# Reordering the chain from batch norm to the first attention scores in an eight-core audio-tower kernel

## The chip, the cores and the metric

The kernel runs as one program on all 8 cores of one Trainium2 chip, each core with its own share of the batch. The metric is device time in microseconds (us) of the slowest core. The engines of a core are named as in the profile: PE (TensorE matmuls), PEld (its weight loads), DVE (VectorE), ACT (ScalarE), POOL (GpSimd) and SP (SyncE, which issues most of the DMA).

## What is computed

A convolution over time with relu and a batch norm over the whole batch, then one attention layer with low-rank query and key/value projections, then a mixture of 8 experts of which every token uses 2. Cut to the part that the change touches:

```python
h = relu(einsum('btf,of->bto', xc, W) + b)
mean, var = h.mean((0, 1)), h.var((0, 1))                  # over all 32 batches
h = (h - mean) * rsqrt(var + EPS) * gamma + beta
x = layernorm(h)                                           # per token
cq, ckv = layernorm(x @ W_dq), layernorm(x @ W_dkv)        # per token, widths 64 and 85
q = concat(cq @ W_uq, rope(cq @ W_qr)); k = concat(ckv @ W_uk, rope(x @ W_kr)); v = ckv @ W_uv
scores = mask(q @ k.T * scale)                             # 252 tokens a batch, 8 heads
h = h + softmax(scores) @ v @ W_o.T
h = h + moe(layernorm(h))                                  # 8 experts, top 2
```

## The kernel before

Every core computes the convolution of all 32 batches, for the batch-norm statistics, and then keeps its own four batches of 252 tokens (two tiles of 126). Each engine has a hand-written program; semaphores alone connect them, and each engine runs its instructions strictly in the order in which they are written. There is no scheduler and no planner.

The stretch that matters here lies between about 27 and 55 us of the span:

- **Batch norm** (DVE, L683 to L700) ends in two columns, scale and shift, announced by `s_bn`.
- **High and low parts.** float32 products are done as three matmuls of reduced-precision pieces (`three`). So the normalised `h` (L900 on DVE for batch 0, L387 on POOL for batches 1 to 3) is split: `hs_hi` by ACT (L452), `hs_lo` as the difference, by DVE for batch 0 (L904) and by POOL for the others (L391).
- **Token statistics.** `stat(g)` on PE puts, per tile of tokens, 278 columns into a PSUM bank (the centred tokens, and the two low-rank projections). Their squares are summed per token: for batch 0 by one ACT square (L457) and three DVE reductions (`token_sums`, L708), for the others by ACT squares that sum as they go (`square_sums`, L464). `token_var(g)` (DVE, four small instructions, L716 to L720), a square root on ACT (`token_root`, L470) and `token_rstd(g)` (DVE, L728 and L654 to L656) follow. g is 0 for batch 0, 1 for batch 1, and 2 for batches 2 and 3 together.
- **Projection.** `project(b)` on PE (L1012 to L1014, 448 columns), then `scale(b)` on DVE (L743 to L757), which ends in `v_ones`.
- **Slots and stack.** `rotate(b)` on POOL (L360, L363) applies the rotary position; `slots_high(b)` on ACT (L480, L485) and `slots_low(b)` on DVE (L767) make the high and low parts; `to_stack(b, k)` on PE (L1093) transposes them, k = 0 for the key side and k = 1 for the query side; `move_stack(b, k)` copies one tile on ACT (L492) and one on DVE (L774); then `score(b, k)` on PE (L1117 and later).
- **Fillers.** `keep_warm(n, bank)` on PE (L1037) issues n matmuls of zeros. Nine stand ahead of `stat(0)`, three ahead of `project(0)`, eight ahead of `to_stack(0, 0)` behind a wait for `v_ones`, twelve between the first two scores.
- **Expert weights on POOL.** `split_weights(k)`, k = 0 to 7, makes the high and low parts of an eighth of the first expert matrix (L350 a cast, L352 a subtraction, both from SBUF to SBUF). They stand between the other POOL steps; the first use of their result is the first expert (`up(0)`), far behind.

`project(2)`, the projection of batch 2, waits for both `move_stack(1, 1)`, and on DVE that copy stands behind `token_var(2)`.

Of the kernel before, what the change touches and what calls it, by code (L numbers as in the profile page):

```python
# [6 lines left out]
F32 = mybir.dt.float32  # L7
# [73 lines left out]
def build(nc, A, out):  # L81
    ctx = ExitStack()
    with ctx:
# [214 lines left out]
        def _(pool):  # L298
# [83 lines left out]

            for k in range(2):
                split_weights(k)

            pool.wait_ge(s_bn, CONV_CH + 2)
            pool.tensor_scalar(group(h, 1), group(relu_own, 1), vecs[:, 8:9], vecs[:, 9:10], ALU.mult, ALU.add)\  # L387
                .then_inc(s_normed1, 1)
            pool.wait_ge(s_normed1, 1)
            pool.wait_ge(s_hs_hi, 2)  # L390
            pool.tensor_tensor(group(hs_lo, 1), group(h, 1), group(hs_hi, 1).bitcast(F32), ALU.subtract)\  # L391
                .then_inc(s_hs_lo1, 1)
            split_weights(2)
            pool.wait_ge(s_token, 16)
            rotate(0)
            for k in range(3, 6):
                split_weights(k)
            rotate(1)
            for k in range(6, W_PIECES):
                split_weights(k)  # L400
            pool.wait_ge(s_ffn_in, 16)
# [4 lines left out]
            pool.tensor_copy(be2_two[:, 0:2 * EXPERTS].rearrange("p (a e) -> p a e", a=2),  # L406
                             be2.rearrange("p (a e) -> p a e", a=1).to_broadcast([D, 2, EXPERTS])).then_inc(s_be2, 1)
            for i in range(1, B):
                if i >= 2:
                    causal(i - 2, (2,))  # L410
                if i + 1 < B:
                    rotate(i + 1)
                causal(i - 1, (0, 1))
# [8 lines left out]
        def _(act):  # L422
# [27 lines left out]
            act.wait_ge(s_bn, CONV_CH + 2)  # L450
            for g in range(len(GROUPS)):
                act.activation(group(hs_hi, g), group(relu_own, g), ACT.Identity, scale=vecs[:, 8:9],  # L452
                               bias=vecs[:, 9:10]).then_inc(s_hs_hi, 1)
            def square(g):
                act.wait_ge(s_stat, g + 1)
                tiles = stat_tiles(g)
                act.activation(squares[:, tiles, :], ps[0:TILE, tiles, 0:STAT_W], ACT.Square).then_inc(s_square, 1)  # L457

            def square_sums(b):

                act.wait_ge(s_stat, b + 1 if b < 2 else 3)
                for j in (2 * b, 2 * b + 1):
                    for k, (at, n) in enumerate(((0, D), (D, Q_PROJ), (D + Q_PROJ, KV_PROJ))):
                        act.activation(squares[:, j, at:at + n], ps[0:TILE, j, at:at + n], ACT.Square,  # L464
                                       accum_out=sums[:, k, j:j + 1]).then_inc(s_square, 1)
# [6 lines left out]
            def slots_high(b):  # L472

                x, sl = x_tok[b % 2], slots[b % 2]
                act.wait_ge(s_rope, b + 1)
                act.wait_ge(s_x, 4 * (b + 1))
                wait(act, s_tr, 4 * (b - 1))
                if b == 0:
                    act.wait_ge(s_pool_c, 3 + 4 + B)
                act.activation(sl[:, :, :, :, 0:DQ].rearrange("p t s h d -> p (t s h) d"),  # L480
                               x[:, :, :, :, :].rearrange("p t s h d -> p (t s h) d"), ACT.Identity)\
                    .then_inc(s_slot_hi, 1)
                for side in range(2):
                    at = DQ * (1 + side)
                    act.activation(sl[:, :, side, :, at:at + DQ], x[:, :, side, :, :], ACT.Identity)\  # L485
                        .then_inc(s_slot_hi, 1)
# [60 lines left out]

            square(0)
            token_root(0)
# [92 lines left out]
        def _(dve):  # L642
# [59 lines left out]

            def token_sums(g):

                dve.wait_ge(s_square, g + 1)
                tiles = stat_tiles(g)
                for k, (at, n) in enumerate(((0, D), (D, Q_PROJ), (D + Q_PROJ, KV_PROJ))):
                    V.tensor_reduce(sums[:, k, tiles], squares[:, tiles, at:at + n], AX.X, ALU.add).then_inc(s_prep, 1)  # L708
                count[s_prep] += 3

            def token_var(g):
                dve.wait_ge(s_prep, count[s_prep])
                dve.wait_ge(s_square, (1, 7, 19)[g])
# [48 lines left out]
            def slots_low(b):  # L762

                dve.wait_ge(s_slot_hi, 3 * b + 1)
                for side in range(2):
                    at = DQ * (2 - side)
# [65 lines left out]
            def router(c, ops):  # L832
# [69 lines left out]
            dve.wait_ge(s_normed, 1)  # L902
            dve.wait_ge(s_hs_hi, 1)
            V.tensor_tensor(group(hs_lo, 0), group(h, 0), group(hs_hi, 0).bitcast(F32), ALU.subtract)\  # L904
                .then_inc(s_hs_lo, 1)
            dve.wait_ge(s_fold_hi, 2)
# [4 lines left out]
            V.tensor_copy(v_bias[:, :], bank(7, D, 1, 300)).then_inc(s_fold_lo, 1)  # L911
            token_sums(0)
            token_var(0)
            token_rstd(0)
            scale(0)
            token_var(1)
            slots_low(0)
            move_stack(0, 0)
            token_rstd(1)
            move_stack(0, 1)  # L920
            for i in range(B - 1):
# [85 lines left out]
        def _(pe):  # L1007
# [48 lines left out]
            def stat(g):  # L1056

                pe.wait_ge((s_hs_lo, s_hs_lo1, s_hs_lo1)[g], 1)
                pe.wait_ge(s_fold_lo, 4 if g == 0 else 7)
                tiles = stat_tiles(g)  # L1060
# [3 lines left out]
                last.then_inc(s_stat, 1)  # L1064

            def project(b):

                if b < 2:
                    pe.wait_ge(s_square, (1, 13)[b])
                    pe.wait_ge(s_fold_lo, 7)  # L1070
# [8 lines left out]
            def to_stack(b, k):  # L1079

                if b >= 1:
                    pe.wait_ge(s_tr_act, 2 * b + k)
                elif k == 1:
                    pe.wait_ge(s_square, 7)
                pe.wait_ge(s_slot_hi, 3 * b + 3)
                pe.wait_ge(s_slot_lo, 2 * b + 2)
                pe.wait_ge(s_v, b + 1)
# [190 lines left out]
            pe.wait_ge(s_relu, CONV_CH)  # L1278
            stat(0)
            keep_warm(3, M0)  # L1280
# [9 lines left out]
            for i in range(B - 1):  # L1290
# [6 lines left out]
                else:  # L1297
                    pe.wait_ge(s_square, 19)
                keep_warm((12, 6, 0)[i], M1)
# [148 lines left out]
```

## Time and profile before

| | |
|---|---|
| median of 3 runs | 158.98 us (158.81 to 159.2) |
| the profiled execution: its own time | 158.93 us |
| its span (first to last instruction) on core 3, the slowest | 157.2 us |
| spans of the 8 cores | 154.9 to 157.2 us |
| PE busy / DVE / ACT / POOL on core 3 | 92% / 60% / 51% / 24% |

Busy shares are averages over stages that have different limits, and PE's share counts its fillers too. All rows below are of core 3 unless they say otherwise. In the timeline a row gives the start in us, the duration in us, the engine, the line and operation, output and input, shapes, a count and, in brackets, how long the engine had been idle before it and who ended that. Rows with a count of more than one are several instructions put together; a duration contains time in which an instruction was held up after its start.

### The profile page before, as it was taken

To read this page: it belongs to the slowest core of one execution; us is meant where nothing else is said; L and a number is where in the kernel's file an instruction comes from. 1 tells how busy PE (TensorE), PEld (TensorE's weight loads), DVE (VectorE), ACT (ScalarE), POOL (GpSimd) and SP (SyncE) were. 2 spreads that over 40 slices of the span, in tenths; PEclk is the share of its full clock that TensorE was granted. 3 is DMA by queue.
4 is the path that set the end of the run, shared out by engine and by line. 5 is a ranking of instruction groups with operands and counts; after the bars stand their busy time and mean duration, and the time that the engine had idled before them with its cause. 6 is when DMAs were issued, how large, how long until landed. Compare 5 with 4: busy or idle time off the path is not lost.

```text
span 157.2 us, 2314 instructions; the slowest of 8 cores (154.9 to 157.2 us)
## 1 busy us (share of the span) xinstructions
PE 144.6 (92%) x791; PEld 90.3 (57%) x791; DVE 94.4 (60%) x237; ACT 79.7 (51%) x172; POOL 37.2 (24%) x84
## 2 busy tenths in 40 slices
PE   6989799996799899998996999999999999999991
PEld 2332345575565757576565667887666665665440
DVE  4035568878697789597483237645746844344641
ACT  3117566527665647386356557894567543333000
POOL 7254000874646014423134610002000000000000
PEclk9999999999999999999998699999999999999999
DMA  5999999200000000000000000000000000001001
GB/s 129 227 238 239 227 224 366 101 4 6 0 0 0 1 5 0 2 4 0 2 0 2 4 0 2 4 0 0 0 2 0 4 0 0 0 0 66 0 0 66
DMA packets 2619, 7.57 MB, mean 48 GB/s; under 512 B 452, under 2 KB 1488, under 8 KB 2352
## 3 DMA queue, kind: packets, MB, share of 16 engines
q1 hardware_dynamic: 2320, 6.86, 16.4%
q10 hardware_dynamic: 288, 0.57, 1.4%
q8 instruction: 6, 0.10, 0.2%
q14 instruction: 5, 0.04, 0.1%
HBM read 6.88 MB, written 0.52 MB: 47 GB/s over the span
## 4 chain that ended last, share of the span: by engine, by line
PE 71%; DMA 11%; DVE 8%; issue 3%; ACT 2%; SPq 2%; DVEq 0%
PE ps L1274 17%; DMA frames<-in_frames_dram 10%; PE ps L1012 7%; PE ps L1014 6%; PE ps L1013 6%; PE ps L1037 5%; PE ps L1049 4%; PE ps L1177 3%; PE ps L1093 3%; DVE neg_max L785 3%; PE ps L1257 2%; PE ps L1126 2%; PE ps L1153 1%; PE ps L1201 1%; SPq L270 1%
## 5 line engine op out<-in xcount | busy, mean ns | idle before, releaser
L972 DVE TENSOR_TENSOR act_f<-act_f,ps 128x1008 f32<-128x1008 f32 x16 | 19.2, 1203 | 18.6 <-PE ps L1257 16.3
L1274 PE MATMUL ps<-act_f,w 128*128 128x504 f32 x64 | 29.5, 586 | 0.0
L615 ACT ACTIVATE act_f<-ps,ffn_pack 128x504 f32<-128x504 f32 x32 | 20.5, 683 | 15.1 <-PE ps L1014 15.0
L1037 PE MATMUL ps<-idle 128*128 128x512 bf16 x63 | 17.5, 418 | 2.6 <-DVE v_ones L757 1.3
L1049 PE MATMUL ps<-frames,conv_in 120*128 120x504 f32 x32 | 16.0, 635 | 2.1 <-DMA frames<-in_frames_dram 1.9
L1274 PEld LDWEIGHTS ps<-act_f,w 128*128 128x128 f32 x64 | 12.0, 189 | 9.9 <-issue 8.9
L785 DVE TENSOR_REDUCE neg_max<-ps 126x2 f32<-126x504 f32 (+1 forms) x24 | 15.2, 676 | 3.2 <-PE ps L1129 2.5
L1012 PE MATMUL ps<-xh,w_hi 128*128 128x504 f32 x32 | 16.2, 507 | 0.0
L509 ACT ACTIVATE p<-ps 126x504 f32<-126x504 f32 x24 | 12.7, 585 | 3.3 <-PE ps L1150 2.4
L674 DVE BATCH_NORM_STATS2 bn<-relu_other 128x6 f32<-128x504 f32 x14 | 9.6, 683 | 7.0 <-ACT relu_other L434 7.0
L434 ACT ACTIVATE relu_other<-ps,conv_in 128x504 f32<-128x504 f32 x14 | 9.5, 679 | 7.0 <-PE ps L1049 7.0
L1037 PEld LDWEIGHTS ps<-idle 128*128 128x128 bf16 x63 | 6.3, 107 | 10.9 <-issue 3.7
L1014 PE MATMUL ps<-xh,w_lo 128*128 128x504 f32 x32 | 12.5, 390 | 0.0
L1013 PE MATMUL ps<-xl,w_hi 128*128 128x504 f32 x32 | 12.5, 389 | 0.0
L1049 PEld LDWEIGHTS ps<-frames,conv_in 120*128 120x128 f32 x32 | 5.7, 196 | 10.4 <-DMA frames<-in_frames_dram 5.9
L1093 PE MATMUL ps<-eye_r,slots 126*128 126x126 f32 x64 | 8.7, 279 | 1.0 <-issue 0.9
L375 POOL TENSOR_SCALAR_AFFINE_SELECT p<-p 126x504 f32<-126x504 f32 (+1 forms) x12 | 9.2, 769 | 0.0
L1093 PEld LDWEIGHTS ps<-eye_r,slots 126*128 126x128 f32 x64 | 7.8, 191 | 2.1 <-issue 1.9
L1257 PE MATMUL ps<-comb_t,pick 128*128 128x504 f32 x16 | 7.9, 493 | 0.0
L1012 PEld LDWEIGHTS ps<-xh,w_hi 128*128 128x128 f32 x32 | 6.0, 189 | 2.8 <-issue 2.1
L1013 PEld LDWEIGHTS ps<-xl,w_hi 128*128 128x128 f32 x32 | 6.0, 189 | 2.6 <-issue 1.9
L373 POOL TENSOR_TENSOR held<-held 1x1 f32<-1x1 f32 x12 | 2.2, 183 | 22.5 <-ACT p L509 21.8
(221 smaller groups left out, 247.2 us busy)
## 6 DMA issues: line engine op xcount, KB each, us to landing
frames<-in_frames_dram SPq DMA_DIRECT2D x4, 472.5 KB, 14.2
frames<-in_frames_dram SPq DMA_DIRECT2D x2, 708.8 KB, 14.9
w_raw<-in_we_dram SPq DMA_DIRECT2D x1, 1024.0 KB, 19.6
w<-in_we_dram SPq DMA_DIRECT2D x1, 1024.0 KB, 21.5
pack<-in_pack_dram ACTq DMA_DIRECT2D x1, 493.0 KB, 7.5
frames<-in_frames_dram SPq DMA_DIRECT2D x2, 236.2 KB, 4.9
out_dram<-total SPq DMA_DIRECT2D x1, 252.0 KB, 2.1
out_dram<-total SPq DMA_DIRECT2D x2, 126.0 KB, 1.8
```

What stands on the lines that cost most here:

```text
L509: act.activation(dst, src, ACT.Exp, scale=SCALE).then_inc(s_exp, 1)
L615: act.activation(act_f[p][:, half, :], bank(UP + 2 * (n % 2) + half, D, CH), ACT.Gelu, bias=be1[:, 2 * e + half:2 * e + half + 1]).then_in ...
L785: V.tensor_reduce(dst, src, AX.X, ALU.max, negate=True).then_inc(s_max, 1)
L972: V.tensor_tensor(act_f[p][:, :, :], act_f[p][:, :, :], share, ALU.mult).then_inc(s_weighed, 1)
L1012: mm(dst, w_hi, x_hi, start=first, stop=False)
L1013: mm(dst, w_hi, x_lo, start=False, stop=False)
L1014: return mm(dst, w_lo, x_hi, start=False, stop=last)
L1037: mm(bank(k, 128, 512), idle[:, 0:128], idle[:, :], start=True, stop=True)
L1049: mm(bank(c % 4, D, CH), conv_w, chunk(frames, c), start=True, stop=True).then_inc(s_conv, 1)
L1093: last = mm(bank(stack_bank(b, k) + t, D, TILE, j * TILE), src, eye_r[:, :], start=True, stop=True)
L1257: mm(bank(spread_bank(n), D, CH), pick[:, e, :], comb_t[c][:, :], start=True, stop=True).then_inc(s_bc, 1)
L1274: last = mm(bank(DOWN[c], D, CH), w2[:, cols], act_f[n % ACTS][:, half, :], start=False, stop=e == EXPERTS - 1 and half == 1)
```

## The change

The edits concern order and grouping; the arithmetic stays the same.

1. POOL: all eight `split_weights` move behind `rotate(0)` and a new wait for `slots_low(0)` (`s_slot_lo` 2): the gate-weight splits first, then two splits, `rotate(1)`, and six splits in a row.
2. `hs_hi` and `hs_lo` of batch 0 are made tile by tile; PE's `first_stat` takes the high parts of both tiles first and the low parts last, and signals each tile by itself.
3. Squares of batch 0: ACT squares tile 0 for DVE to sum (`token_sums`), and sums tile 1 itself.
4. DVE: `slots_low(0)` stands ahead of `token_var(1)`, and `token_rstd(1)` behind both `move_stack(0, ...)`.
5. `slots_high` and `slots_low` make side 1 (keys) first, and `to_stack(b, 0)` waits for that side alone.

```diff
@@ POOL
-            for k in range(2):
-                split_weights(k)
             pool.wait_ge(s_bn, CONV_CH + 2)
             pool.tensor_scalar(group(h, 1), ...).then_inc(s_normed1, 1)
...
-            split_weights(2)
             pool.wait_ge(s_token, 16)
             rotate(0)
-            for k in range(3, 6):
-                split_weights(k)
-            rotate(1)
-            for k in range(6, W_PIECES):
-                split_weights(k)
+            pool.wait_ge(s_slot_lo, 2)
             pool.wait_ge(s_ffn_in, 16)
...
+            for k in range(2):
+                split_weights(k)
+            rotate(1)
+            for k in range(2, W_PIECES):
+                split_weights(k)
@@ ACT
-            for g in range(len(GROUPS)):
-                act.activation(group(hs_hi, g), group(relu_own, g), ACT.Identity, scale=vecs[:, 8:9],
+            for cols in (slice(0, TILE), slice(TILE, T), slice(T, N_TOK)):
+                act.activation(hs_hi[:, cols], relu_own[:, cols], ACT.Identity, scale=vecs[:, 8:9],
                                bias=vecs[:, 9:10]).then_inc(s_hs_hi, 1)
...
-                for side in range(2):
+                for side in (1, 0):
...
-            square(0)
+            square()
+            square_sums(0, (1,))
             token_root(0)
@@ DVE
-            V.tensor_tensor(group(hs_lo, 0), group(h, 0), group(hs_hi, 0).bitcast(F32), ALU.subtract)\
-                .then_inc(s_hs_lo, 1)
+            for j in range(2):
+                cols = slice(j * TILE, (j + 1) * TILE)
+                dve.wait_ge(s_hs_hi, j + 1)
+                V.tensor_tensor(hs_lo[:, cols], h[:, cols], hs_hi[:, cols].bitcast(F32), ALU.subtract).then_inc(s_hs_lo, 1)
...
             scale(0)
+            slots_low(0)
             token_var(1)
-            slots_low(0)
             move_stack(0, 0)
+            move_stack(0, 1)
             token_rstd(1)
-            move_stack(0, 1)
@@ PE
+            def first_stat():
+
+                pe.wait_ge(s_fold_lo, 4)
+                for j in range(2):
+                    pe.wait_ge(s_hs_hi, j + 1)
+                    x = hs_hi[:, j * TILE:(j + 1) * TILE]
+                    mm(bank(j, TILE, STAT_W), x, stat_hi[:, :], start=True, stop=False)
+                    mm(bank(j, TILE, STAT_W), x, stat_lo[:, :], start=False, stop=False)
+                for j in range(2):
+                    pe.wait_ge(s_hs_lo, j + 1)
+                    mm(bank(j, TILE, STAT_W), hs_lo[:, j * TILE:(j + 1) * TILE], stat_hi[:, :], start=False, stop=True)\
+                        .then_inc(s_stat, 1)
...
-                pe.wait_ge(s_slot_hi, 3 * b + 3)
-                pe.wait_ge(s_slot_lo, 2 * b + 2)
+                pe.wait_ge(s_slot_hi, 3 * b + 2 + k)
+                pe.wait_ge(s_slot_lo, 2 * b + 1 + k)
```

Three places show how instructions move. The first is POOL between the end of its preparation (L339) and `rotate(1)`, as a difference from before to the change; `w_hi` and `w_lo` are the two instructions of one `split_weights`, `gw_hi` to `be_two` the gate weights, and line numbers behind the edit shift by a few.

```order
 L339 TENSOR_SCALAR wk_g<-pack 85x256
+L384 TENSOR_SCALAR h<-relu_own,vecs 128x756
+L388 TENSOR_TENSOR hs_lo<-h,hs_hi 128x756
+L360 TENSOR_TENSOR rope<-rope,token_pack 126x128
+L363 TENSOR_TENSOR x_tok<-rope 126x32x2
+L394 CAST gw_hi<-ffn_pack 128x64
+L396 TENSOR_TENSOR gw_lo<-ffn_pack,gw_hi 128x64
+L397 MEMSET be_two 128x112
+L398 COPY be_two<-ffn_pack 128x16
 L350 CAST w_hi<-w_raw 128x256
 L352 TENSOR_TENSOR w_lo<-w_raw,w_hi 128x256
```

The normalisation, `rotate(0)` and the gate weights now stand ahead of the first split; six of the eight splits now stand behind `rotate(1)`, where there were two.

The second is DVE from the end of `scale(0)` to the start of `scale(1)`: first before, then with the change.

```order
L757 TENSOR_TENSOR v_ones<-ps,rstd 126x16x16
L716 TENSOR_SCALAR varis<-sums 126x2
L717 TENSOR_SCALAR rwork<-varis 126x2
L718 SCALAR_TENSOR_TENSOR varis<-sums,rwork 126x2
L720 SCALAR_TENSOR_TENSOR varis<-sums,rwork 126x2
L767 TENSOR_TENSOR slots<-x_tok,slots 126x2x8x18 x2
L774 CAST stack<-ps 128x4x126
L728 RECIPROCAL rstd<-sums 126x3x2
L654 TENSOR_TENSOR rwork<-rstd 126x3x2
L655 SCALAR_TENSOR_TENSOR rwork<-rwork,varis 126x3x2
L656 SCALAR_TENSOR_TENSOR rstd<-rwork,rstd 126x3x2
L774 CAST stack<-ps 128x4x126
```

And with the change:

```order
L755 TENSOR_TENSOR v_ones<-ps,rstd 126x16x16
L765 TENSOR_TENSOR slots<-x_tok,slots 126x2x8x18 x2
L714 TENSOR_SCALAR varis<-sums 126x2
L715 TENSOR_SCALAR rwork<-varis 126x2
L716 SCALAR_TENSOR_TENSOR varis<-sums,rwork 126x2
L718 SCALAR_TENSOR_TENSOR varis<-sums,rwork 126x2
L772 CAST stack<-ps 128x4x126 x2
L726 RECIPROCAL rstd<-sums 126x3x2
L653 TENSOR_TENSOR rwork<-rstd 126x3x2
L654 SCALAR_TENSOR_TENSOR rwork<-rwork,varis 126x3x2
L655 SCALAR_TENSOR_TENSOR rstd<-rwork,rstd 126x3x2
```

The low parts moved ahead of the four small instructions of `token_var(1)`, and the two copies into the stack now follow each other.

The third is PE at the first statistics, between the nine fillers and `project(0)`: first before, then with the change.

```order
L1037 MATMUL ps<-idle 128x512 x9
L1012 MATMUL ps<-stat_hi,hs_hi 126x278
L1013 MATMUL ps<-stat_lo,hs_hi 126x278
L1014 MATMUL ps<-stat_hi,hs_lo 126x278
L1012 MATMUL ps<-stat_hi,hs_hi 126x278
L1013 MATMUL ps<-stat_lo,hs_hi 126x278
L1014 MATMUL ps<-stat_hi,hs_lo 126x278
L1037 MATMUL ps<-idle 128x512 x3
```

And with the change:

```order
L1036 MATMUL ps<-idle 128x512 x9
L1070 MATMUL ps<-stat_hi,hs_hi 126x278
L1071 MATMUL ps<-stat_lo,hs_hi 126x278
L1070 MATMUL ps<-stat_hi,hs_hi 126x278
L1071 MATMUL ps<-stat_lo,hs_hi 126x278
L1074 MATMUL ps<-stat_hi,hs_lo 126x278 x2
L1036 MATMUL ps<-idle 128x512 x3
```

The number of matmuls and of fillers is the same; the two that need `hs_lo` come last, and tile 0 is complete one matmul before the end.

## Rows read from the trace of the kernel before

**Rows 1.** Spans of the cores: span, mean clock granted to TensorE.

```profile
core 0: 156.9 us, clock 1.000
core 3: 157.2 us, clock 0.989
```

**Rows 2.** Timeline of PE from the first fillers to the projection of batch 2.

```profile
29.45 2.10 PE L1037 MATMUL ps<-idle 128*128 128x512 bf16 x9
31.64 0.36 PE L1012 MATMUL ps<-stat_hi,hs_hi 128*126 128x278 f32 x1
...
38.51 1.90 PE L1037 MATMUL ps<-idle 128*128 128x512 bf16 x8 [1.33 <-DVE v_ones L757]
41.36 1.97 PE L1093 MATMUL ps<-eye_r,slots 126*128 126x126 f32 x16 [0.95 <-issue]
...
44.24 0.36 PE L1014 MATMUL ps<-proj_hi,hs_lo 128*126 128x448 f32 x1
44.73 0.66 PE L1117 MATMUL ps<-stack 64*126 64x126 f32 x8
...
54.08 0.44 PE L1012 MATMUL ps<-proj_hi,hs_hi 128*126 128x448 f32 x1
```

**Rows 3.** Timeline of DVE over the same stretch.

```profile
30.80 0.73 DVE L904 TENSOR_TENSOR hs_lo<-h,hs_hi 128x252 fp32r<-128x252 f32 x1 [0.29 <-ACT hs_hi L452]
...
34.24 0.54 DVE L716 TENSOR_SCALAR varis<-sums 126x2 f32<-126x2 f32 x1
...
35.02 0.16 DVE L718 SCALAR_TENSOR_TENSOR varis<-sums,rwork 126x2 f32<-126x2 f32 x1
35.22 0.16 DVE L720 SCALAR_TENSOR_TENSOR varis<-sums,rwork 126x2 f32<-126x2 f32 x1
...
38.56 0.70 DVE L717 TENSOR_SCALAR rwork<-varis 126x2 f32<-126x2 f32 x1
...
39.70 1.56 DVE L767 TENSOR_TENSOR slots<-x_tok,slots 126x288 fp32r<-126x288 f32 x2
...
43.90 0.68 DVE L774 CAST stack<-ps 128x504 fp32r<-128x504 f32 x1
44.64 0.23 DVE L743 TENSOR_TENSOR rope<-ps,rstd 126x64 f32<-126x64 f32 x1
...
47.64 0.82 DVE L767 TENSOR_TENSOR slots<-x_tok,slots 126x288 fp32r<-126x288 f32 x2
...
52.58 0.16 DVE L716 TENSOR_SCALAR varis<-sums 126x4 f32<-126x4 f32 x1
```

**Rows 4.** Timeline of POOL over the same stretch.

```profile
31.75 1.85 POOL L391 TENSOR_TENSOR hs_lo<-h,hs_hi 128x756 fp32r<-128x756 f32 x1 [0.48 <-ACT hs_hi L452]
...
38.50 0.73 POOL L352 TENSOR_TENSOR w_lo<-w_raw,w_hi 128x256 fp32r<-128x256 f32 x1
...
46.06 0.40 POOL L350 CAST w_hi<-w_raw 128x256 fp32r<-128x256 f32 x1
...
47.68 1.36 POOL L352 TENSOR_TENSOR w_lo<-w_raw,w_hi 128x256 fp32r<-128x256 f32 x1
```

**Rows 5.** Timeline of ACT from the statistics weights to the first slots.

```profile
26.44 0.40 ACT L445 ACTIVATE stat_hi<-ps 128x278 fp32r<-128x278 f32 x1
...
32.69 0.63 ACT L457 ACTIVATE squares<-ps 126x556 f32<-126x556 f32 x1 [1.09 <-PE ps L1014]
...
35.67 0.28 ACT L464 ACTIVATE squares<-ps 126x128 f32<-126x128 f32 x1
...
36.26 0.21 ACT L464 ACTIVATION_READ_ACCUMULATOR squares<-ps 126x1 f32 x1
...
38.21 0.69 ACT L480 ACTIVATE slots<-x_tok 126x576 fp32r<-126x576 f32 x1 [1.06 <-POOL x_tok L363]
```

**Rows 6.** Stretches: length, busy of PE, PEld, DVE, ACT, POOL (instructions), clock, DMA.

```profile
37.00:38.50 1.50, 0.18 (x2) 0.00 (x0) 1.50 (x7) 0.44 (x3) 1.11 (x3) 1.00 0.00 0
...
86.00:88.00 2.00, 2.00 (x25) 1.28 (x28) 0.77 (x4) 1.97 (x4) 1.29 (x3) 0.50 0.03 8
```

More of the change, by code:

```diff
@@ L389, in _ @@
             pool.wait_ge(s_normed1, 1)
-            pool.wait_ge(s_hs_hi, 2)
+            pool.wait_ge(s_hs_hi, 3)
             pool.tensor_tensor(group(hs_lo, 1), group(h, 1), group(hs_hi, 1).bitcast(F32), ALU.subtract)\
                 .then_inc(s_hs_lo1, 1)
-            split_weights(2)
             pool.wait_ge(s_token, 16)
             rotate(0)
-            for k in range(3, 6):
-                split_weights(k)
-            rotate(1)
-            for k in range(6, W_PIECES):
-                split_weights(k)
+            pool.wait_ge(s_slot_lo, 2)
             pool.wait_ge(s_ffn_in, 16)
@@ L450, in _, with square, square_sums @@
             act.wait_ge(s_bn, CONV_CH + 2)
-            for g in range(len(GROUPS)):
-                act.activation(group(hs_hi, g), group(relu_own, g), ACT.Identity, scale=vecs[:, 8:9],
+            for cols in (slice(0, TILE), slice(TILE, T), slice(T, N_TOK)):
+                act.activation(hs_hi[:, cols], relu_own[:, cols], ACT.Identity, scale=vecs[:, 8:9],
                                bias=vecs[:, 9:10]).then_inc(s_hs_hi, 1)
[L454 to L462, printed above, removed]
+            def square():
+                act.wait_ge(s_stat, 1)
+                act.activation(squares[:, 0, :], ps[0:TILE, 0, 0:STAT_W], ACT.Square).then_inc(s_square, 1)
+            def square_sums(b, halves=(0, 1)):
+                act.wait_ge(s_stat, b + 2 if b < 2 else 4)
+                for j in (2 * b + t for t in halves):
                     for k, (at, n) in enumerate(((0, D), (D, Q_PROJ), (D + Q_PROJ, KV_PROJ))):
@@ L701, in _, with token_sums @@
             dve.wait_ge(s_bn, CONV_CH + 2)
-            def token_sums(g):
-                dve.wait_ge(s_square, g + 1)
-                tiles = stat_tiles(g)
+            def token_sums():
+                dve.wait_ge(s_square, 1)
                 for k, (at, n) in enumerate(((0, D), (D, Q_PROJ), (D + Q_PROJ, KV_PROJ))):
-                    V.tensor_reduce(sums[:, k, tiles], squares[:, tiles, at:at + n], AX.X, ALU.add).then_inc(s_prep, 1)
+                    V.tensor_reduce(sums[:, k, 0:1], squares[:, 0, at:at + n], AX.X, ALU.add).then_inc(s_prep, 1)
                 count[s_prep] += 3
@@ L712, in token_var @@
                 dve.wait_ge(s_prep, count[s_prep])
-                dve.wait_ge(s_square, (1, 7, 19)[g])
+                dve.wait_ge(s_square, (4, 10, 22)[g])
                 tiles = stat_tiles(g)
@@ L764, in slots_low @@
                 dve.wait_ge(s_slot_hi, 3 * b + 1)
-                for side in range(2):
+                for side in (1, 0):
                     at = DQ * (2 - side)
@@ L902, in _ @@
             dve.wait_ge(s_normed, 1)
-            dve.wait_ge(s_hs_hi, 1)
-            V.tensor_tensor(group(hs_lo, 0), group(h, 0), group(hs_hi, 0).bitcast(F32), ALU.subtract)\
-                .then_inc(s_hs_lo, 1)
+            for j in range(2):
+                cols = slice(j * TILE, (j + 1) * TILE)
+                dve.wait_ge(s_hs_hi, j + 1)
+                V.tensor_tensor(hs_lo[:, cols], h[:, cols], hs_hi[:, cols].bitcast(F32), ALU.subtract).then_inc(s_hs_lo, 1)
             dve.wait_ge(s_fold_hi, 2)
@@ L911, in _ @@
             V.tensor_copy(v_bias[:, :], bank(7, D, 1, 300)).then_inc(s_fold_lo, 1)
-            token_sums(0)
+            token_sums()
             token_var(0)
@@ L1056, in stat @@
             def stat(g):
-                pe.wait_ge((s_hs_lo, s_hs_lo1, s_hs_lo1)[g], 1)
-                pe.wait_ge(s_fold_lo, 4 if g == 0 else 7)
+                pe.wait_ge(s_hs_lo1, 1)
                 tiles = stat_tiles(g)
@@ L1064, in stat @@
                 last.then_inc(s_stat, 1)
+            def first_stat():
[9 more added lines that the diff above has]
+                        .then_inc(s_stat, 1)
             def project(b):
                 if b < 2:
-                    pe.wait_ge(s_square, (1, 13)[b])
+                    pe.wait_ge(s_square, (4, 16)[b])
                     pe.wait_ge(s_fold_lo, 7)
@@ L1083, in to_stack @@
                 elif k == 1:
-                    pe.wait_ge(s_square, 7)
-                pe.wait_ge(s_slot_hi, 3 * b + 3)
-                pe.wait_ge(s_slot_lo, 2 * b + 2)
+                    pe.wait_ge(s_square, 10)
+                pe.wait_ge(s_slot_hi, 3 * b + 2 + k)
+                pe.wait_ge(s_slot_lo, 2 * b + 1 + k)
                 pe.wait_ge(s_v, b + 1)
@@ L1278, in _ @@
             pe.wait_ge(s_relu, CONV_CH)
-            stat(0)
+            first_stat()
             keep_warm(3, M0)
@@ L1297, in _ @@
                 else:
-                    pe.wait_ge(s_square, 19)
+                    pe.wait_ge(s_square, 22)
                 keep_warm((12, 6, 0)[i], M1)
```

## The prediction

> **What bounds the kernel now.** The spans of the cores come first: core 3 is the slowest and lost some time to a lower clock, core 0 lost none and ends 0.3 us earlier [rows 1]. Then the chain of work that ended last shows that from 27 us on the span is one chain without a second branch of equal length: batch norm, first statistics, projection, slots, stack, first scores, and from there a PE and DVE chain to the end. What is saved ahead of the first score is therefore saved at the end, unless something behind it takes it back. The timeline of each engine shows what ends last at each step. Two things are to be seen there. First, PE waits twice: 1.33 us for `v_ones`, and, after eight fillers, 0.95 us more for the slots, whose low parts end at 41.26 [rows 2, 3]. Second, some small DVE instructions are held up: one of 0.16 us takes 0.54 or 0.70 us, and the two subtractions of the slots take 1.56 us at 39.70 but 0.82 us at 47.64 [rows 3]. Each time a POOL split is running: the one that started at 38.50 ends at 39.23, the DVE instruction beside it at 39.26; at 47.68 DVE was first, and POOL's subtraction took 1.36 us instead of 0.73 [rows 3, 4]. So DVE and POOL hold each other up, instruction by instruction, where both work from SBUF to SBUF.
>
> **The change, step by step (core 3).** *Batch norm.* Without splits beside it, scale and shift come some tenths earlier. I count this at nothing: the nine fillers start at 29.45 and end at 31.55, and the first statistics start at 31.64 [rows 2]. What is left is the wait for `hs_lo`, which ended at 31.53 [rows 3]. Ready earlier, PE can start between 0.09 us earlier (the end of the fillers) and some 0.25 (matmuls overlap at their ends); I take 0.20, so 31.44.
>
> *First square.* Six matmuls lie between 31.64 and the square at 32.69 [rows 2, 5]; tile 0 closes one matmul earlier, 0.13. The square starts at 32.69 - 0.20 - 0.13 = 32.36. With 278 instead of 556 columns it takes 0.40 (the same width at 26.44) instead of 0.63 [rows 5]. Now ACT's sums of tile 1 are late, not DVE's half-size reductions: three squares of one tile take 35.67 to 36.47, 0.80 [rows 5]. 32.36 + 0.40 + 0.80 = 33.56, less up to 0.1 of overlap: `token_var(0)` starts at 33.53 instead of 34.24 [rows 3]. Gain so far 0.71.
>
> *`token_var(0)`* ran from 34.24 to 35.38, 1.14 us. Four instructions 0.20 us apart (35.02, 35.22) and 0.16 at the end make 0.76 [rows 3]; the rest was the split beside its first one. POOL now waits there for `rotate(0)`. Gain 0.38, together 1.09. `project(0)` also has to wait for the sums of tile 1 and starts some tenths later than now, but it is needed only when `token_rstd(0)` is done; I count it at nothing, with some 0.4 us of cover. Root, `token_rstd(0)` and `scale(0)` keep their lengths: `v_ones` 1.09 earlier, the eight fillers start at 37.42 instead of 38.51 [rows 2].
>
> *Slots.* `slots_high(0)` moves from 38.21 [rows 5] to about 37.15. The first subtraction follows its first instruction (0.69), 0.41 us of the 0.82 [rows 3]: side 1 is ready at about 38.3. PE is not: its eight fillers run 1.90 us [rows 2], less some 0.15 of overlap, so `to_stack(0, 0)` starts at 39.2 instead of 41.36. Gain 2.16, and the filler, not the slots, is late next. That cover of 0.9 us also makes the price of any hold-up of slots or ACT here zero.
>
> *First scores.* From the start of `to_stack` to the last projection matmul is 44.24 - 41.36 = 2.88, plus 0.2 to the next one: 42.3. DVE's second copy, no longer behind `token_rstd(1)`, ends near 39.2 + 1.97 + 0.68 = 41.9 instead of 44.58 [rows 2, 3]. The first score starts at 42.3 instead of 44.73 [rows 2]: gain 2.4. `token_rstd(1)` now follows the copy (0.8 us), so `scale(1)` starts at 42.6 instead of 44.64 [rows 3]: gain 2.0.
>
> *What takes some back.* POOL has six splits behind `rotate(1)` instead of two. `rotate(1)` hangs on `scale(1)`: the first split began 46.06 - 44.64 = 1.42 us after it [rows 3, 4], now 44.0. A split takes 1.15 (47.68 - 46.06 = 1.62 is one split and one cast of 0.40 with its gap) [rows 4]. The subtractions of `slots_low(1)` stand where they stood against `scale(1)`, so once more POOL waits, 1.36 - 0.73 = 0.63 [rows 4]. POOL ends at 44.0 + 6 x 1.15 + 0.63 = 51.5. `token_var(2)`, at 52.58 before [rows 3], would start at 50.2 to 50.5. It is the same kind of four small instructions that were held up at 34.24 and 38.56, and POOL still has 1.0 to 1.3 us of splits: its last instruction starts when POOL ends, about 51.57, instead of 50.9. Behind it stand `move_stack(1, 1)` and with that `project(2)`: 54.08 came 0.90 after the last instruction of `token_var(2)` (52.58 + 0.60) [rows 2, 3]. Now 52.47: gain 1.61. From there everything moves as one piece.
>
> *The rest.* The gate weights ahead of the splits delay POOL by under 1 us at a place where it then waits for `scale(1)`; the expert weights are needed more than 30 us after POOL is done. Side 1 first for later batches hands `to_stack(b, 0)` its data 0.4 us sooner (half of 0.82 [rows 3]); PE's order, or DVE's maxima, stand in front, so nothing, at most 0.3. No DMA is added or moved.
>
> **Sum.** 2.4 to the first score, 0.8 given back at `project(2)`: 1.6. The profiled execution took 158.93 us, its span 157.2 and 1.73 around it; 158.93 - 1.6 = 157.3. The median of the runs is 158.98, no real difference.
>
> **Rivals.** *A, the late splits do not bite.* If POOL ends before `token_var(2)`, or DVE wins each time, the gain stays 2.2 to 2.4: 156.7. For it: at 47.64 DVE was first and lost nothing [rows 3]. Against: at 38.56 and 34.24 it lost, and POOL has several instructions left.
>
> *B, the second `hs_lo` of batch 0 comes behind POOL's.* DVE's subtraction at 30.80 took 0.73 us, though half-microsecond work, since POOL's normalisation ran beside it [rows 3]. Now there are two such subtractions, and POOL's own of 1.85 us [rows 4] becomes ready about 0.1 to 0.2 us after the second one can start. If POOL is first, DVE stands for 1.85 us, then does the projection's low parts and the bias, and `token_var(0)` starts about 1.0 later than above: gain 0.6, 158.3. Against: POOL's subtraction waited 0.48 us for ACT's high parts [rows 4], and ACT now has one instruction more ahead of them. The Trainium skill, in SBUF: State Buffer, section Who interferes with whom, says that a DVE instruction with two SBUF inputs and a GpSimd instruction that reads SBUF exclude each other for a whole instruction, and that issue order decides which one stands. By that rule B costs the full length of POOL's instruction; by the row of 30.80 alone, where DVE lost at most half a microsecond, it would cost that and the time would be about 157.8. The trace agrees with the rule at 38.56 and 47.68.
>
> *C, the clock.* Core 3 ran at half clock, the 1.2 GHz level, over 86 to 88 us [rows 6], behind a wait of PE; core 0 did not [rows 1]. Shifted by 1.6 us, the drop can fall on core 0, which ends 0.3 earlier without it: two microseconds at half clock cost about 1.0, so 156.9 + 1.0 - 1.6 + 1.73 = 158.0. In the changed stretch I expect no drop: the present wait of 1.33 us left the clock at 1.00 [rows 2, 6], and the waits get shorter.
>
> *D, slower.* If the DVE instructions that read PSUM (maxima, copies) hold POOL up as the slots did, each of the five other late splits stretches by 0.63, POOL ends 3.2 us later, and `token_var(2)`, which cannot finish before it, moves `project(2)` with it: 1.6 slower than before, 160.5. It decides from 0.32 us a split on. Against: the cast at 46.06 and the split behind it kept their 0.40 and 1.15 beside such work [rows 4].
>
> *E, no change:* the chain is no chain, and the first score's gain is lost in a branch that I did not see: 158.9. Against: the fillers, which follow PE's own pace, carry it on.
>
> **Chances.** Forecast 0.53 (its own range 156.9 to 157.7), A 0.17, C 0.15, B 0.08, D 0.04, E 0.03. A change of 0.3%, 0.5 us, is about what a measurement of this kernel can tell from none. Faster by more: forecast, A, C and most of B, 0.90; within it E and the rest of B, 0.06; slower 0.04. The range reaches from A's far end, 2.4 plus 0.1, to C and the better half of B: 156.4 to 158.2, which holds about 0.86 of the cases.
>
> **What would show it.** Right: the first statistics within 0.3 us of 31.4; `token_var(0)` without a hold-up; fillers straight into `to_stack` near 39.2; the first score near 42.3; the last small instruction of `token_var(2)` ending just behind a POOL subtraction near 51.6; PE standing before `project(2)` at 52.4. Wrong: a DVE subtraction of 1 us or more at 31 us (B); `project(2)` near 51.8 (A); POOL's late splits longer than 1.2 us each (D); a granted clock of 0.50 on another core (C).

## The result, and the profile after

The changed kernel takes **157.55 us** in the median of 19 runs; the kernel before, run beside it on the same chips, takes 159.19 (19 runs too). The ratio is **0.9899, 95% interval 0.9877 to 0.9921**: 1.0% faster, with no change well outside the interval. Forecast were 157.3 and a gain of 1.6; the difference of the medians is 1.64. One run of each kernel took over 175 us, in a slower state of the cores, and the ratio leaves both out.

The spans of the profiled execution (156.45 us) come first.

```profile
core 4: 154.3 us, clock 1.000
core 6: 154.7 us, clock 0.988
```

Core 6 is the slowest and the only one with a lowered clock, so its times are not those of the change alone; it has a part to itself below. The rows here are of core 4, which was undisturbed. Of core 3 before and core 4 after, the last small matmul of the weight folding, the one right ahead of the nine fillers, started within 0.11 us of each other: before (PE timeline of core 3)

```profile
29.21 0.38 PE L1032 MATMUL ps<-pack 85*128 85x1 f32 x2
```

and after, the first row of the PE timeline of core 4, which answers to [rows 2]:

```profile
29.32 0.38 PE L1031 MATMUL ps<-pack 85*128 85x1 f32 x2
29.56 2.10 PE L1036 MATMUL ps<-idle 128*128 128x512 bf16 x9
31.31 0.48 PE L1070 MATMUL ps<-stat_hi,hs_hi 128*126 128x278 f32 x1
...
37.44 1.90 PE L1036 MATMUL ps<-idle 128*128 128x512 bf16 x8
38.99 2.09 PE L1104 MATMUL ps<-eye_r,slots 126*128 126x126 f32 x16
...
42.27 0.66 PE L1128 MATMUL ps<-stack 64*126 64x126 f32 x8
...
52.29 0.44 PE L1011 MATMUL ps<-proj_hi,hs_hi 128*126 128x448 f32 x1 [0.56 <-DVE stack L772]
```

Take 0.11 off each start to compare. The fillers now run straight into `to_stack(0, 0)` (37.44 + 1.90 is later than 38.99, since matmuls overlap at their ends), where [rows 2] had a gap of 0.95; and the first score starts 2.57 earlier (42.16 against 44.73). But ahead of `project(2)`, PE stands 0.56 for DVE's copy into the stack. The DVE timeline of the same core, for [rows 3], shows why:

```profile
30.14 0.99 DVE L904 TENSOR_TENSOR hs_lo<-h,hs_hi 128x126 fp32r<-128x126 f32 x2 [0.19 <-ACT hs_hi L449]
...
33.54 0.17 DVE L714 TENSOR_SCALAR varis<-sums 126x2 f32<-126x2 f32 x1 [0.19 <-ACT squares L462]
...
34.15 0.16 DVE L718 SCALAR_TENSOR_TENSOR varis<-sums,rwork 126x2 f32<-126x2 f32 x1
...
37.87 0.83 DVE L765 TENSOR_TENSOR slots<-x_tok,slots 126x288 fp32r<-126x288 f32 x2 [0.49 <-ACT slots L478]
...
42.53 0.23 DVE L741 TENSOR_TENSOR rope<-ps,rstd 126x64 f32<-126x64 f32 x1
...
50.11 0.28 DVE L714 TENSOR_SCALAR varis<-sums 126x4 f32<-126x4 f32 x1
50.43 0.30 DVE L715 TENSOR_SCALAR rwork<-varis 126x4 f32<-126x4 f32 x1
50.77 0.16 DVE L716 SCALAR_TENSOR_TENSOR varis<-sums,rwork 126x4 f32<-126x4 f32 x1
50.97 0.58 DVE L718 SCALAR_TENSOR_TENSOR varis<-sums,rwork 126x4 f32<-126x4 f32 x1
51.47 0.67 DVE L772 CAST stack<-ps 128x504 fp32r<-128x504 f32 x1
```

And POOL's, for [rows 4]:

```profile
31.48 1.84 POOL L388 TENSOR_TENSOR hs_lo<-h,hs_hi 128x756 fp32r<-128x756 f32 x1 [0.68 <-ACT hs_hi L449]
...
43.95 0.40 POOL L350 CAST w_hi<-w_raw 128x256 fp32r<-128x256 f32 x1
...
45.58 1.36 POOL L352 TENSOR_TENSOR w_lo<-w_raw,w_hi 128x256 fp32r<-128x256 f32 x1
...
49.65 0.72 POOL L352 TENSOR_TENSOR w_lo<-w_raw,w_hi 128x256 fp32r<-128x256 f32 x1
50.32 0.40 POOL L350 CAST w_hi<-w_raw 128x256 fp32r<-128x256 f32 x1
50.79 0.74 POOL L352 TENSOR_TENSOR w_lo<-w_raw,w_hi 128x256 fp32r<-128x256 f32 x1
```

`token_var(0)` is free of hold-ups (33.54 to 34.31, 0.77 us), and so are the slots of batch 0 (0.83 instead of 1.56). `token_var(2)` takes 1.44 us where its four instructions need 0.76: the first stands until POOL's subtraction of 49.65 ends (50.37, and the DVE instruction at 50.39), the second until the cast of 50.32 ends (50.72 and 50.73), the third starts between two POOL instructions and is free, and the last stands until the subtraction of 50.79 ends (51.53 and 51.55). On ACT, for [rows 5], tile 0 is squared for DVE in 0.40 instead of 0.63 us and the sums of tile 1 (not given whole here: three pairs like the one below) follow at once:

```profile
32.35 0.40 ACT L455 ACTIVATE squares<-ps 126x278 f32<-126x278 f32 x1 [1.02 <-PE ps L1074]
32.65 0.27 ACT L462 ACTIVATE squares<-ps 126x128 f32<-126x128 f32 x1
32.81 0.20 ACT L462 ACTIVATION_READ_ACCUMULATOR squares<-ps 126x1 f32 x1
...
33.22 0.22 ACT L462 ACTIVATION_READ_ACCUMULATOR squares<-ps 126x1 f32 x1
```

Since the cores reach this stretch at different times, the comparisons below count from the start of that folding matmul on each core, and over cores with an undisturbed clock, which agree at each place within 0.25 us before and 0.06 after. A column gives the start unless it says otherwise; the last is the end of the span (mean of those cores).

| us from the last folding matmul | first statistics | `token_var(0)` | `to_stack(0,0)` | first score | `scale(1)` | `token_var(2)` ends | `project(2)` | end |
|---|---|---|---|---|---|---|---|---|
| before, six cores | 2.21–2.42 | 4.81–5.02 | 11.93–12.15 | 15.29–15.51 | 15.21–15.43 | 23.89–24.12 | 24.63–24.86 | 126.8 |
| after, seven cores | 2.00 | 4.22 | 9.67 | 12.96 | 13.21 | 22.24 | 22.97 | 125.1 |

The first score gained 2.4, `project(2)` 1.77 in the mean (24.74 to 22.97), and the end 1.7: from `project(2)` on the kernel moved as one piece. What lies between can be read more sharply: on all cores of all eleven profiles kept here, those with a lowered clock too, `token_var(2)` starts 7.84 to 7.93 us after the first score, and `project(2)` 0.73 to 0.75 us after `token_var(2)` ends. So the gain at `project(2)` is the gain at the first score (2.44), less what `token_var(2)` takes longer (1.43 instead of 0.75).

**Core 6** was 1.65 us behind the others by `token_var(0)` (5.87 instead of 4.22). Its windows (columns as in [rows 6]) and its PE rows:

```profile
25.00:27.00 2.00, 2.00 (x11) 1.44 (x10) 1.88 (x8) 0.71 (x3) 0.00 (x0) 1.00 0.87 358
27.00:29.00 2.00, 1.93 (x10) 1.12 (x10) 1.68 (x6) 1.34 (x3) 1.11 (x1) 0.80 0.06 18
29.00:31.00 2.00, 2.00 (x7) 0.81 (x6) 1.21 (x5) 0.45 (x1) 1.41 (x1) 0.50 0.00 0
31.00:33.00 2.00, 1.87 (x10) 1.19 (x8) 0.45 (x3) 0.89 (x7) 0.41 (x1) 0.85 0.03 8
```

```profile
27.89 3.31 PE L1036 MATMUL ps<-idle 128*128 128x512 bf16 x8
30.63 0.79 PE L1070 MATMUL ps<-stat_hi,hs_hi 128*126 128x278 f32 x1
```

The clock fell to 0.50, the 1.2 GHz level, under the nine fillers (one record is missing), which took 3.31 us instead of 2.10. PE had been busy without a gap on the folding matmuls before, at clock 1.00.

### The profile page after: what moved, and what is told of

It reads as the page before. It is cut to its first block, busy times and chain, and to the rows that moved or that the text cites. A ratio compares the mean times of both kernels' runs of the same rounds, so it can differ in the third digit from the quotient of the medians.

```text
span 154.7 us, 2317 instructions; the slowest of 8 cores (152.8 to 154.7 us)
## 1 busy us (share of the span) xinstructions
PE 142.0 (92%) x787; PEld 90.3 (58%) x791; DVE 92.7 (60%) x238; ACT 80.4 (52%) x179; POOL 36.9 (24%) x84
## 4 chain that ended last, share of the span: by engine, by line
PE 70%; DVE 11%; DMA 9%; ACT 2%; issue 2%; SPq 1%; POOL 1%; DVEq 0%
PE ps L1285 17%; DMA frames<-in_frames_dram 9%; PE ps L1011 6%; PE ps L1013 6%; PE ps L1012 6%; PE ps L1036 5%; PE ps L1048 4%; PE ps L1104 3%; DVE neg_max L783 3%; PE ps L1268 2%; PE ps L1188 2%; PE ps L1137 2%; PE ps L1212 1%; DVE x_tok L750 1%; SPq L270 1%
## 5 line engine op out<-in xcount | busy, mean ns | idle before, releaser
L1048 PE MATMUL ps<-frames,conv_in 120*128 120x504 f32 x32 | 14.7, 599 | 2.3 <-DMA frames<-in_frames_dram 2.1
```

Of the source, the lines that this page charges most:

```text
L1048: mm(bank(c % 4, D, CH), conv_w, chunk(frames, c), start=True, stop=True).then_inc(s_conv, 1)
```

## The experiments

**My theory.** The gain of 2.4 at the first score is partly given back at `token_var(2)`, whose instructions each stand for the POOL instruction beside them. *Rival:* DVE cannot go on before POOL's whole row of splits is done, as my prediction worded it. A second question is which edit earned what.

### The late splits moved away

The last two of the six splits go behind POOL's first causal masks (which follow `rotate(2)`) and behind `rotate(3)`:

```diff
-            for k in range(2, W_PIECES):
+            for k in range(2, 6):
                 split_weights(k)
...
+                if i == 2:
+                    split_weights(7)
...
+                if i == 1:
+                    split_weights(6)
```

> As the changed kernel, but only four splits behind rotate(1); the last two stand behind POOL's first causal masks and behind rotate(3). Places are counted from the start of the last folding matmul on a core whose clock stayed up (changed kernel: first score 12.96, token_var(2) 1.43 long, projection of batch 2 at 22.97, end 125.05). Theory (the late splits hold token_var(2) up, and its end moves the projection): token_var(2) 0.76 long, projection at 22.3 to 22.45 (PE itself was idle only 0.55 us there), end 0.5 to 0.65 sooner than in the changed kernel, about 2.3 below the kernel before. Rival (the projection waits for PE's own order or for ACT's copy): projection at 22.97 and no gain.

`token_var(2)` on core 2:

```profile
48.86 0.16 DVE L718 TENSOR_SCALAR varis<-sums 126x4 f32<-126x4 f32 x1
...
49.46 0.16 DVE L722 SCALAR_TENSOR_TENSOR varis<-sums,rwork 126x4 f32<-126x4 f32 x1
49.54 0.68 DVE L776 CAST stack<-ps 128x504 fp32r<-128x504 f32 x1
```

0.76 us instead of 1.43; `project(2)` at 22.30 instead of 22.97, the end at 124.4. The 0.67 that the late splits cost are back. The time, 157.79 (ratio 0.9896, 0.9853 to 0.9938), does not show it: in this profile the four slowest cores all have a lowered clock, so the size rests on the other four, which agree within 0.02 us at `project(2)`.

### Two more late splits

The same two pieces are split once more behind the six, into the same place with the same values, and `up(0)` waits for them:

```diff
+            for k in (W_PIECES - 2, W_PIECES - 1):
+                split_weights(k, 2)
```

> The changed kernel with the last two splits done twice, so eight splits stand behind rotate(1). Theory 1, as the prediction put it (the last instruction of token_var(2) starts when POOL ends): token_var(2) ends 2.3 us later than 22.24, the projection of batch 2 at 25.3, time 2.3 above the changed kernel. Theory 2 (each DVE instruction waits for one POOL instruction and then goes): token_var(2) between 1.4 and 2.0 long, projection at 23.0 to 23.5; the three instructions of token_rstd(2) are held as well, which is hidden behind the projection unless they end after 24.5; time 0 to 0.6 above the changed kernel.

DVE and then POOL, core 2:

```profile
49.79 0.29 DVE L716 TENSOR_SCALAR varis<-sums 126x4 f32<-126x4 f32 x1
...
50.65 0.58 DVE L720 SCALAR_TENSOR_TENSOR varis<-sums,rwork 126x4 f32<-126x4 f32 x1
51.16 0.67 DVE L774 CAST stack<-ps 128x504 fp32r<-128x504 f32 x1
...
51.99 0.40 DVE L655 TENSOR_TENSOR rwork<-rstd 126x12 f32<-126x12 f32 x1
```

```profile
50.48 0.73 POOL L352 TENSOR_TENSOR w_lo<-w_raw,w_hi 128x256 fp32r<-128x256 f32 x1
...
52.78 0.75 POOL L352 TENSOR_TENSOR w_lo<-w_raw,w_hi 128x256 fp32r<-128x256 f32 x1
```

POOL ends 2.3 us later (53.53 instead of 51.21), yet `token_var(2)` has the same 1.43 us and `project(2)` stays at 22.97; 157.56 us (0.9899, 0.9854 to 0.9945). The rival is out: one DVE instruction stands for one POOL instruction, whatever is queued behind that one. That the last of the four ended with POOL's last subtraction was a coincidence of counts. `token_rstd(2)`, held now and then (0.40), has the room.

### The POOL edit undone, and alone

The first kernel is the changed one with POOL's order of before; the second is the kernel before with POOL's new order only.

```diff
-            pool.wait_ge(s_slot_lo, 2)
-            for k in range(2): split_weights(k)
-            rotate(1)
-            for k in range(2, W_PIECES): split_weights(k)
+            for k in range(3, 6): split_weights(k)
+            rotate(1)
+            for k in range(6, W_PIECES): split_weights(k)
```

(first kernel; its splits 0 to 2 also go back ahead of `rotate(0)`. The second has the reverse.)

> The changed kernel with POOL's order put back as it was before (splits between the other steps); all other edits stay. Theory (splits hold DVE's small instructions up wherever they stand, so the POOL edit only moves the price): token_var(0) held 0.38 longer, first score 13.3 to 13.8 instead of 12.96, token_var(2) free again (0.76), projection of batch 2 at 22.8 to 23.2 against 22.97: time within 0.3 us of the changed kernel. Rival (the POOL edit carries the gain): projection of batch 2 beyond 23.7, time more than 0.7 us above the changed kernel.

> The kernel before with only POOL's new order. Theory: token_var(0) 0.76 instead of 1.14, token_var(1) and the slots' subtractions free, so to_stack about 1.5 sooner (10.4 to 10.6 against 12.0) and the first score at 13.7 to 14.0; then token_var(2) is held as in the changed kernel, the projection of batch 2 comes 9.7 to 9.8 behind the start of scale(1), at 23.4 to 23.7, a gain of about 1.2 us. Rival (the order on the other engines carries the gain): under 0.5 us gained.

| | `token_var(0)` | first score | `project(2)` | end | time, ratio |
|---|---|---|---|---|---|
| POOL edit undone | 4.22 | 13.7–13.9 | 23.1–23.3 | 125.3 | 157.62, 0.9896 (0.9858–0.9934) |
| POOL edit alone | 4.71 | 14.14 | 23.9–24.1 | 126.4 | 158.62, 0.996 (0.9931–0.9989) |

Undone, `token_var(0)` takes 1.5 to 1.7 us instead of 0.77 on the cores with an undisturbed clock, more than the 0.38 us expected, and the first score is 0.85 later than with the whole change, but `token_var(2)` is free (0.75), and what is left at `project(2)` is 0.2. POOL's new order moved the hold-up from batch 0 to `token_var(2)`, and the change would have been nearly as fast without it. Alone it gave 0.7 at `project(2)` and 0.4 at the end, not the 1.2 expected. Two hold-ups on DVE account for it (core 1):

```profile
41.67 0.59 DVE L653 SCALAR_TENSOR_TENSOR rstd<-rwork,rstd 126x6 f32<-126x6 f32 x1
42.29 0.68 DVE L771 CAST stack<-ps 128x504 fp32r<-128x504 f32 x1
...
51.17 0.73 DVE L714 TENSOR_SCALAR rwork<-varis 126x4 f32<-126x4 f32 x1
```

A split, now beside `token_rstd(1)`, held one of its instructions, and in the old order on DVE the copy for the first score stands behind it, so the first score came at 14.14 instead of 13.7 to 14.0; later one instruction of `token_var(2)` was held (1.16 to 1.33 us in all). The expectation had counted that second hold-up, but from `scale(1)`; counted from the first score, 14.14 + 7.85 + 1.32 + 0.74 = 24.05.

### The squares undone

ACT squares both tiles in one instruction again, and DVE sums both:

```diff
-                act.wait_ge(s_stat, 1)
-                act.activation(squares[:, 0, :], ...)
+                act.wait_ge(s_stat, 2)
+                act.activation(squares[:, 0:2, :], ...)
...
-            square_sums(0, (1,))
```

> The changed kernel with batch 0's squares as before: one ACT square of both tiles, DVE sums both. Theory (a step of 0.4 to 0.5 us in the sum): the square starts at 3.16, token_var(0) at 4.7 instead of 4.22, and all behind it 0.5 later, projection of batch 2 at 23.4 to 23.5. Rival (project(0), which no longer waits for tile 1's sums, gives it back): projection of batch 2 at 22.9 to 23.1.

The first statistics stay at 2.00, `token_var(0)` comes at 4.71 instead of 4.22, the first score at 13.46 and `project(2)` at 23.46: 0.49 later at each place, as expected; 157.82 us (0.9914, 0.9876 to 0.9953). Edits 2, 4 and 5 were not undone one by one, so how the rest of the gain divides among them is not shown.

### Fewer fillers: eight to four, and nine to four

```diff
-            keep_warm(8, TR)
+            keep_warm(4, TR)
```

> The changed kernel with four instead of eight fillers ahead of to_stack(0, 0). Places from the start of the last folding matmul, on cores whose clock stayed up. Theory (the fillers, not the slots, end last there, with 0.6 us of cover): to_stack at 9.0 to 9.15 instead of 9.67, first score 12.3 to 12.5 instead of 12.96, projection of batch 2 at 22.3 to 22.5 instead of 22.97. Rival 1 (the slots end last anyway): to_stack stays at 9.6 to 9.7. Rival 2 (fewer fillers let the clock fall to 1.2 GHz in this stretch): granted clock under 1.00 between 9 and 14, and the first score not sooner.

`to_stack(0, 0)` came at 9.12 instead of 9.67 and the first score at 12.30 instead of 12.96: the eight fillers were late, not the slots. But at `project(2)` only 0.24 of it was left. The loss is at `token_var(2)`: it starts 0.60 earlier, but takes 1.78 instead of 1.43 us, since its first instruction now starts just behind a POOL subtraction and stands for it. `scale(1)` also gained only 0.24, for a reason of its own. On core 3 (DVE, then POOL)

```profile
40.47 0.59 DVE L654 SCALAR_TENSOR_TENSOR rwork<-rwork,varis 126x6 f32<-126x6 f32 x1
```

```profile
40.27 0.76 POOL L352 TENSOR_TENSOR w_lo<-w_raw,w_hi 128x256 fp32r<-128x256 f32 x1
```

an instruction of `token_rstd(1)`, having moved ahead, met a split and stood till its end (41.03, and the DVE instruction at 41.06); the last run below shows that this hold-up hardly reaches `project(2)`. No drop of the clock appeared at the shortened fillers. 157.56 us (0.9881, 0.9824 to 0.9937).

The other filler block, ahead of the first statistics (`WARM` holds the numbers of fillers):

```diff
-WARM = (8, 5, 8, 3, 8, 9, 8, 8, 8, 4)
+WARM = (8, 5, 8, 3, 8, 4, 8, 8, 8, 4)
```

> The changed kernel with four instead of nine fillers ahead of the first statistics. Theory (the early batch norm is hidden by these fillers, as the prediction counted it): first statistics at 0.9 to 1.0 instead of 2.0; DVE, which still has the projection's low parts and the bias to do, is late next, so token_var(0) at 3.3 to 3.5 instead of 4.22 and the projection of batch 2 at 22.1 to 22.3. Rival 1 (the batch norm is as late as the fillers): first statistics beyond 1.7. Rival 2 (the clock): the granted clock falls on more cores between the folding and the first square than in the changed kernel (one of eight there), each at a cost of 1.65 us, and the time is no better.

The statistics start at 0.92 instead of 2.00, so the nine fillers hid about 1 us by which the high parts are ready earlier. `token_var(0)` starts 0.92 earlier, but its first instruction is held by POOL's own `hs_lo`; DVE and POOL, core 4:

```profile
31.01 0.69 DVE L714 TENSOR_SCALAR varis<-sums 126x2 f32<-126x2 f32 x1
31.74 0.17 DVE L715 TENSOR_SCALAR rwork<-varis 126x2 f32<-126x2 f32 x1
```

```profile
29.87 1.81 POOL L388 TENSOR_TENSOR hs_lo<-h,hs_hi 128x756 fp32r<-128x756 f32 x1 [0.67 <-ACT hs_hi L449]
```

31.01 + 0.69 = 31.70; 29.87 + 1.81 = 31.68. That takes back 0.53 of the 0.92, and `project(2)` comes at 22.60, not at the 22.1 to 22.3 expected; 156.77 us (0.9867, 0.9821 to 0.9912). The clock fell on cores 1, 5 and 7 under the first fillers or statistics, but they were at most 0.75 us behind the others at `project(2)`.

### All three together, and the splits spread out

The first kernel joins the late splits moved away and both cuts of fillers.

> The changed kernel with the last two splits moved away, four fillers ahead of to_stack(0, 0) and four ahead of the first statistics. Theory (the three terms add): projection of batch 2 at 20.9 to 21.2 instead of 22.97, end 1.8 to 2.0 sooner on cores whose clock stayed up, time near 155.6. Rival (the clock falls more often, or one wait hides the other): under 1 us gained.

First score 11.90, `token_var(2)` free, `project(2)` 21.32, end 123.4. **155.40 us, ratio 0.9782 (0.9745 to 0.982)**: clearly faster than the change, a little less than expected at `project(2)`. The first score has gained what the two filler cuts gave there singly (0.66 and 0.38; 1.06 together), and `token_var(2)` 0.68. What ends last there now? The second kernel takes the splits off `token_rstd(1)` as well:

```diff
-            for k in range(2):
-                split_weights(k)
             rotate(1)
-            for k in range(2, 6):
+            for k in range(4):
                 split_weights(k)
```

(the other four go one by one behind later steps of POOL.)

> The kernel with all three edits (e7), and no split ahead of rotate(1): four behind it, the other four one by one behind later causal masks and behind rotate(3). There, two splits ahead of rotate(1) still met token_rstd(1), of which one instruction took 0.59 instead of 0.17 in the kernel with half the fillers. Theory (that hold-up ends last ahead of scale(1)): scale(1) at 12.1 to 12.2 behind the last folding matmul instead of 12.58, projection of batch 2 at 20.85 to 21.0 instead of 21.32, 0.4 us sooner at the end on cores whose clock stayed up. Rival (the projection of batch 1 or the first scores end last there): scale(1) moves, projection of batch 2 stays at 21.3. Rival 2 (the splits spread over the later chain hold DVE up there): projection sooner, end not.

`scale(1)` moved up by 0.42, from 12.58 to 12.16, `project(2)` by 0.07, to 21.25; the first score stayed at 11.90. So the rival was right: the chain there runs over the first scores, the fillers between them and DVE's maxima, not over `scale(1)`. On core 2 the maxima that stand right ahead of `token_var(2)` waited for PE's scores:

```profile
46.90 1.27 DVE L785 TENSOR_REDUCE neg_max<-ps 126x2 f32<-126x504 f32 x2 [0.26 <-PE ps L1142]
48.09 0.16 DVE L716 TENSOR_SCALAR varis<-sums 126x4 f32<-126x4 f32 x1
```

The time is 155.54 us, ratio 0.9734 (0.9694 to 0.9774) to its own runs of before: not to be told apart from the kernel ahead of it. Both beat the change and the kernel before.

## Why the prediction was right

*The chain.* Right. The end moved with `project(2)`, and no second branch took the gain (rival E). One place was late in the sum: `token_var(2)` was to start at 50.2 to 50.5 and started at 50.0 on the scale of core 3, with the first score, which had gained 2.56 there and not 2.4.

*First statistics, 31.44 forecast.* On the scale of core 3, 2.00 behind 29.21 is 31.21: the term of 0.20 was too small for that core, 0.43. In the kernel before the cores differ here (2.21 to 2.43), after it they all stand at 2.00, and the run with four fillers shows that the fillers end last. Either of two edits gives this step by itself: the statistics start at 2.00 with the POOL edit undone and with the POOL edit alone. I had allowed 0.09 to 0.25 and so taken the overlap of matmuls too small: the statistics start 0.35 before the fillers end (31.31 against 29.56 + 2.10). On core 1, which was earlier before, the gain was 0.21.

*Squares and `token_var(0)`.* Right: 4.22 is 33.43 on the scale of core 3, forecast 33.53; with the squares undone 0.49 of it is gone. `token_var(0)` took 0.76 as worked out.

*`to_stack` and first score, gains of 2.16 and 2.4.* Measured 2.26 to 2.48 and 2.33 to 2.56. That the fillers are late next, and the slots some half a microsecond before them, is shown by the run with four; my 0.9 us of cover was too large, since four fillers fewer are 0.86 us (the eight take 1.90, the four that remained 1.04) and `to_stack` gained 0.55.

*What is given back.* The place and the size were right (`token_var(2)` 1.43 instead of 0.76; a gain at `project(2)` of 1.77 in the mean, 1.90 on the scale of core 3, against 1.61), and moving the splits away gave 0.67 back. The reason was half right. I wrote that the last instruction "starts when POOL ends"; it starts beside POOL's last subtraction and ends with it, and with two more splits it ends no later. Of the 0.67 only 0.42 is that last instruction; the first two, which the prediction left at their own length, stood for 0.12 and 0.13. That this term came out was luck: the two counts happened to end together. The Trainium skill, in SBUF — State Buffer, section Who interferes with whom, has the exclusion last one whole instruction and go to whichever was issued first. The runs agree: 0.58 beside a POOL subtraction of 0.73, and nothing for the splits queued behind it. Of the two rows that the prediction sets beside its rule for two SBUF inputs, only that of 47.68 is such a case; the instruction at 38.56 reads one tile (`varis`) and was held all the same.

*Rivals.* A, no hold-up, is wrong: it was 0.67. B did not occur: DVE's two subtractions end at 31.13, POOL's starts at 31.48, a margin of 0.35 that ACT's later high parts leave. D fell twice: POOL's late splits kept their 1.15 us beside DVE's work on PSUM (only the one beside `slots_low(1)` took longer, its subtraction 1.36 instead of 0.73), and the mechanism by which it was to reach `project(2)`, that `token_var(2)` cannot finish before POOL, does not exist. C, the drop of the clock on another core, happened, in another place than at 86 us: core 6, under the first fillers. It did not lift the time to C's 158.0, because before, too, the slowest core was nearly always one with such a drop. Take 17 runs of the kernel before, those beside the first experiments, and 18 of the changed kernel: the slowest core had a mean clock under 0.9925 in 15 of the 17 and in all 18. Its span is 157.56 us in the mean before and 155.84 after, 1.7 apart, and the cores above that clock are about as far apart (155.50 and 153.73).

## What to carry to other kernels

Work on GpSimd that is not urgent was not free here beside small VectorE instructions from SBUF to SBUF (reciprocals excepted): each one that started while a GpSimd instruction was under way stood until that instruction ended, so ask of a moved block which small instructions it will lie beside at its new place, and count instructions that meet, not lengths of queues. Fillers that keep the matmul engine busy are a floor under everything ahead of them: after each gain look whether a filler block now ends last, and shorten it with the gain. When a change has several edits, undo each by itself: here the largest one to look at was worth 0.2 of 1.77 us on top of the others, and 0.7 by itself.

## What the runs showed of the hardware

- The clock fell to the 1.2 GHz level under PE work without gaps: after folding matmuls at 100% busy and clock 1.00, the fillers of core 6 ran at 0.50 to 0.80 and cost 1.65 us. In the 17 and 18 runs named above 51% of the cores before and 38% after had a mean clock under 0.9925, and these were 1.3 and 1.6 us slower than the others. At the first fillers, one to four of the eight cores came 1.6 to 1.7 us late to `token_var(0)` in each profile of a changed kernel with nine of them there; with four fillers a core that lost there was 0.2 to 0.8 us late at `project(2)` (22.76 to 23.35 instead of 22.60; with all three changes 21.98 to 22.16 instead of 21.32). In the profile before, no core lost there, and cores 3 and 7 later. What sets a drop off is left open; no run varied the folding matmuls.
- A DVE instruction of 0.16 us alone took up to 0.74 us beside GpSimd work, and splits are not the only such work: beside `hs_lo` of 1.81 us one took 0.69. Over all eleven profiles, 257 instructions of `token_var` and `token_rstd` between 28 and 58 us took more than 0.24 us, and every one ended 0.01 to 0.04 us behind the POOL instruction that was running when it started.
- Two kinds were not held. The reciprocals of `token_rstd` also go from SBUF to SBUF, yet with two more splits they took 0.21 us, as elsewhere, beside a subtraction that still had 0.60 us to run. DVE's copies from PSUM into the stack took at most 0.69 us in all 237 cases that started beside a POOL instruction.
